# Feed-forward half: VectorE adds the first bias while it empties PSUM, ScalarE applies three layer norms, VectorE's order rearranged

## The diff under test

The bias matmul and its diagonal matrix are gone. VectorE empties each F1 buffer into a new SBUF buffer (upre, f32, two of them), multiplies by the token's scale and adds the bias, now kept in f32; GELU reads that buffer and TensorE waits for this unload instead of for GELU. For all three layer norms the step x * rstd - mean * rstd moves from VectorE to ScalarE (apply_x, apply_h, apply_f). VectorE's list is cut in smaller pieces and put in another order; b1x is loaded on SyncE's queue, not on GpSimd's.

```diff
@@ -162,11 +162,11 @@
     ln1b = sb2("ln1b", [128, D], F16)
     ln2w = sb2("ln2w", [128, HID], F16)
     ln2b = sb2("ln2b", [128, HID], F16)
-    b1x = sb2("b1x", [128, HID], BF16)
-    dsc = [sb2("dsc0", [128, 128], BF16), sb2("dsc1", [128, 128], BF16)]
+    b1x = sb2("b1x", [128, HID], F32)
     b2x = sb2("b2x", [128, D], F32)
     xq = sb2("xq", [128, 6 * D], F32)
     gel = [sb2("gel0", [128, HID], F16), sb2("gel1", [128, HID], F16)]
+    upre = [sb2("upre0", [128, 1024], F32), sb2("upre1", [128, 1024], F32)]
     qxfm = [sb2("qxfm0", [128, D], BF16), sb2("qxfm1", [128, D], BF16)]
     qhfm = sb2("qhfm", [128, HID], BF16)
     h1 = [sb2("h1a", [128, D], F16), sb2("h1b", [128, D], F16)]
@@ -266,6 +266,7 @@
...
@@ -277,6 +278,12 @@
...
 
@@ -426,6 +433,7 @@
 
         load_xq(0)
         load_xq(1)
+        q.dma_start(b1x[:], b1_d.broadcast_to([128, HID])).then_inc(bias_in, 16)
         q.dma_start(b2x[:], b2_d.broadcast_to([128, D])).then_inc(bias_in, 16)
         for j in range(4):
             load_w2(j)
@@ -511,7 +519,6 @@
         for (dst, row, width) in ((ln1w, 0, D), (ln1b, 1, D), (ln2w, 2, HID), (ln2b, 3, HID)):
             q.dma_start(dst[:], ln_d[row:row + 1, 0:width].broadcast_to([128, width])
                         ).then_inc(rows_in, 16)
-        q.dma_start(b1x[:], b1_d.broadcast_to([128, HID])).then_inc(rows_in, 16)
 
         for c in range(-1, NTT + 2):
             if c >= 2:
@@ -718,19 +725,15 @@
         def ffn1(c, j):
             n = 4 * c + j
             if n >= 2:
-                e.wait_ge(gel_done, n - 1)
+                e.wait_ge(u_ready, n - 1)
             if c == 0:
                 e.wait_ge(w1_in[j], 16)
-                e.wait_ge(rows_in, 5 * 16)
             for half in range(2):
                 for kc in range(8):
                     lo = kc * HID + j * 1024 + half * 512
                     i = e.matmul(F1[n % 2][:, half * 512:(half + 1) * 512],
                                  qxfm[c % 2][:, kc * 128:(kc + 1) * 128],
-                                 w1r[:, lo:lo + 512], start=(kc == 0), stop=False)
-                lo = j * 1024 + half * 512
-                i = e.matmul(F1[n % 2][:, half * 512:(half + 1) * 512], dsc[c % 2][:],
-                             b1x[:, lo:lo + 512], start=False, stop=True)
+                                 w1r[:, lo:lo + 512], start=(kc == 0), stop=(kc == 7))
             i.then_inc(f1_full, 1)
 
         def ffn2(d, b):
@@ -1013,8 +1016,8 @@
                 L.settle()
                 L.done(e.reciprocal(swcol[:], iswcol[:]), th_ready)
 
-        e.wait_ge(rows_in, 5 * 16)
-        e.wait_ge(bias_in, 16)
+        e.wait_ge(rows_in, 4 * 16)
+        e.wait_ge(bias_in, 2 * 16)
         for i in range(2):
             e.wait_ge(x2_st[i], 16 * (NTT // 2))
         L.settle()
@@ -1037,28 +1040,30 @@
                    v1_ready)
 
         def norm_in_b(c):
+            e.wait_ge(r1_ready, c + 1)
+            L.done(e.scalar_tensor_tensor(sm1[:, 2:3], mv1[:, 0:1], -1.0, sm1[:, 1:2],
+                                          ALU.mult, ALU.mult), n1_ready)
+
+        def norm_in_c(c):
             h = h1[c % 2]
-            e.wait_ge(r1_ready, c + 1)
-            step(e.scalar_tensor_tensor(sm1[:, 2:3], mv1[:, 0:1], -1.0, sm1[:, 1:2],
-                                        ALU.mult, ALU.mult))
-            if c >= 2:
-                e.wait_ge(t_full, qx_fill[c - 2])
-            L.settle()
-            step(e.tensor_scalar(h[:], xq[:, (c % 6) * D:(c % 6 + 1) * D], sm1[:, 1:2],
-                                 sm1[:, 2:3], ALU.mult, ALU.add))
-            L.settle()
+            e.wait_ge(hx_ready, c + 1)
             step(e.tensor_tensor(h[:], h[:], ln1w[:], ALU.mult))
             L.settle()
             step(e.tensor_tensor(h[:], h[:], ln1b[:], ALU.add))
             L.settle()
-            if c >= 2:
-                e.wait_ge(gel_done, 4 * (c - 1))
-            c1 = c1col[:, c % 2:c % 2 + 1]
-            scale_of(h, sm1[:, 4:6], c1, 0)
-            step(e.reciprocal(sm1[:, 6:7], c1))
-            L.settle()
-            step(e.tensor_scalar(dsc[c % 2][:], identb[:], sm1[:, 6:7], None, ALU.mult))
+            scale_of(h, sm1[:, 4:6], c1col[:, c % 2:c % 2 + 1], 0)
             L.done(e.tensor_scalar(h[:], h[:], sm1[:, 5:6], MAGIC, ALU.mult, ALU.add), qx_ready)
+
+        def unload(c, j):
+            n = 4 * c + j
+            e.wait_ge(f1_full, n + 1)
+            if n >= 2:
+                e.wait_ge(gel_done, n - 1)
+            if j == 0:
+                L.settle()
+            L.done(e.scalar_tensor_tensor(upre[n % 2][:], F1[n % 2][:], c1col[:, c % 2:c % 2 + 1],
+                                          b1x[:, j * 1024:(j + 1) * 1024], ALU.mult, ALU.add),
+                   u_ready)
 
         def norm_hidden(c):
             g = gel[c % 2]
@@ -1074,14 +1079,17 @@
             L.settle()
             L.done(e.tensor_tensor(sm2[:, 2:3], sm2[:, 1:2], sm2[:, 4:5], ALU.subtract), v2_ready)
             e.wait_ge(r2_ready, c + 1)
-            step(e.scalar_tensor_tensor(sm2[:, 5:6], sm2[:, 0:1], -1.0, sm2[:, 3:4],
-                                        ALU.mult, ALU.mult))
-            L.settle()
-            step(e.tensor_scalar(g[:], g[:], sm2[:, 3:4], sm2[:, 5:6], ALU.mult, ALU.add))
-            L.settle()
-            step(e.tensor_tensor(g[:], g[:], ln2w[:], ALU.mult))
-            L.settle()
-            step(e.tensor_tensor(g[:], g[:], ln2b[:], ALU.add))
+            L.done(e.scalar_tensor_tensor(sm2[:, 5:6], sm2[:, 0:1], -1.0, sm2[:, 3:4],
+                                          ALU.mult, ALU.mult), n2_ready)
+
+        def norm_hidden_b(c):
+            g = gel[c % 2]
+            for half in range(2):
+                cols = slice(half * 2048, (half + 1) * 2048)
+                e.wait_ge(gn_ready, 4 * c + 2 * half + 2)
+                step(e.tensor_tensor(g[:, cols], g[:, cols], ln2w[:, cols], ALU.mult))
+                L.settle()
+                step(e.tensor_tensor(g[:, cols], g[:, cols], ln2b[:, cols], ALU.add))
             L.settle()
             scale_of(g, sm2[:, 6:8], c2col[:, c % 2:c % 2 + 1], 1)
             for half in range(2):
@@ -1098,28 +1106,42 @@
             L.done(e.tensor_scalar(sm3[:, 0:1], mv3[:, 1:2], 1e-5, None, ALU.add), v3_ready)
 
         def norm_out_b(c):
+            e.wait_ge(r3_ready, c + 1)
+            L.done(e.scalar_tensor_tensor(sm3[:, 2:3], mv3[:, 0:1], -1.0, sm3[:, 1:2],
+                                          ALU.mult, ALU.mult), n3_ready)
+
+        def norm_out_c(c):
             xs = xq[:, (c % 6) * D:(c % 6 + 1) * D]
-            e.wait_ge(r3_ready, c + 1)
-            step(e.scalar_tensor_tensor(sm3[:, 2:3], mv3[:, 0:1], -1.0, sm3[:, 1:2],
-                                        ALU.mult, ALU.mult))
-            L.settle()
-            step(e.tensor_scalar(fout[:], fout[:], sm3[:, 1:2], sm3[:, 2:3], ALU.mult, ALU.add))
-            L.settle()
+            e.wait_ge(fn_ready, c + 1)
             L.done(e.tensor_tensor(xs, xs, fout[:], ALU.add), y_ready)
 
         norm_in_a(0)
         norm_in_b(0)
+        norm_in_c(0)
         for c in range(NTT + 2):
+            if c < NTT:
+                unload(c, 0)
             if c >= 2:
                 norm_out_a(c - 2)
+            if c < NTT:
+                unload(c, 1)
             if c >= 2:
                 norm_out_b(c - 2)
             if c + 1 < NTT:
                 norm_in_a(c + 1)
+            if c < NTT:
+                unload(c, 2)
             if c + 1 < NTT:
                 norm_in_b(c + 1)
+            if c >= 2:
+                norm_out_c(c - 2)
             if c < NTT:
+                unload(c, 3)
                 norm_hidden(c)
+            if c + 1 < NTT:
+                norm_in_c(c + 1)
+            if c < NTT:
+                norm_hidden_b(c)
 
     def scalar_program():
         e = nc.scalar
@@ -1316,13 +1338,11 @@
         def gelu(c, j):
             n = 4 * c + j
             blk = gel[c % 2][:, j * 1024:(j + 1) * 1024]
-            e.wait_ge(f1_full, n + 1)
-            e.wait_ge(qx_ready, c + 1)
+            e.wait_ge(u_ready, n + 1)
             if c >= 2:
                 e.wait_ge(t_full, qh_fill[4 * (c - 2) + j])
             s0 = (c % 2) * 4 + j
-            L.done(e.activation(blk, F1[n % 2][:], AF.Gelu, scale=c1col[:, c % 2:c % 2 + 1],
-                                accum_out=gsum[:, s0:s0 + 1]),
+            L.done(e.activation(blk, upre[n % 2][:], AF.Gelu, accum_out=gsum[:, s0:s0 + 1]),
                    gel_done)
             L.settle()
             L.done(e.activation(junk[:], blk, AF.Square, accum_out=gsq[:, s0:s0 + 1]), gsq_done)
@@ -1332,17 +1352,52 @@
                 e.wait_ge(f2_blk, 4 * (d - 1) + b + 1)
             unload_t(qhfm[:, b * 1024:(b + 1) * 1024], qh_fill[4 * d + b])
 
+        def apply_x(c):
+            e.wait_ge(n1_ready, c + 1)
+            if c >= 2:
+                e.wait_ge(t_full, qx_fill[c - 2])
```

(52 more changed lines are left out.)

## The program it belongs to

```python
def act_quant_fake(x):                       # per token
    scale = 127.0 / clip(max(abs(x)), EPS, None)
    return clip(round(x * scale), -128, 127) / scale
def weight_quant_fake(w):                    # per tensor
    scale = 1.0 / clip(mean(abs(w)), EPS, None)
    return clip(round(w * scale), -1, 1) / scale
def bitlinear(x, w, b):
    return act_quant_fake(x) @ weight_quant_fake(w).T + b

h   = layernorm(x, ln1_w, ln1_b)             # 1024 wide
h   = bitlinear(h, w1, b1)                   # 1024 -> 4096
h   = gelu(h)
h   = layernorm(h, ln2_w, ln2_b)             # 4096 wide
out = bitlinear(h, w2, b2)                   # 4096 -> 1024
x   = x + layernorm(out)
```

## The kernel as it stood

| before | |
|---|---|
| median of 3 runs | 2102.37 us (2093.17 to 2110.53) |
| profiled execution: own time, span | 2092.01 us, 2090.4 us |
| spans of the 8 cores | 2076.8 to 2090.4 us |
| busy, whole span: PE, VectorE, ScalarE, GpSimd | 82%, 67%, 51%, 13% |
| 1500 to 1980 us (480 us): PE, VectorE, ScalarE busy | 480.00, 373.77, 225.30 us |
| granted TensorE clock there | 1.00 |
| one tile on VectorE: eviction of F2 with its moments, L1095 to L1098 | 1715.02 to 1718.26 us |
| moments of the next input, L780 to L1036 | 1721.57 to 1723.43 us |
| input norm from L1050 to the rounding L1061 | 1725.41 to 1729.91 us |
| statistics of the hidden norm, L1067 to L1077 | 1731.24 to 1733.26 us |
| ScalarE: apply of 128x1024 f32 (L1141); unload of a transposed block (L1314) | 1241 ns; 1113 ns |
| landing after issue at the start of this half: ln2b; b1x | 31.9; 37.6 us |

### Profiler output for the unedited kernel

How to read it: one execution, slowest core, us unless ns; L and a number is a source line. 1 busy time by engine, 2 the same in 40 slices (tenths; PEclk the granted TensorE clock), 3 DMA queues, 4 the chain that set the end, 5 groups by cost and what they waited for, 6 DMA issues and landing times.

```text
span 2090.4 us, 33652 instructions; the slowest of 8 cores (2076.8 to 2090.4 us)
## 1 busy us (share of the span) xinstructions
PE 1712.2 (82%) x11058; PEld 931.8 (45%) x11058; DVE 1407.8 (67%) x2286; ACT 1075.1 (51%) x1842; POOL 266.6 (13%) x393
## 2 busy tenths in 40 slices
PE   0426888888877777886079999999999999999997
PEld 0224555555544444553034444444444444444443
DVE  3314777777677767775058777777787787787784
ACT  2325666666667767774044444544544544544542
POOL 0001222222222222221000000000000000000000
PEclk9868898888888888997589999999999999999998
DMA  7156777777566666773920110110110110100100
GB/s 238 66 141 193 222 231 225 231 224 226 173 209 205 201 211 181 218 230 121 195 65 21 41 41 21 41 41 21 41 41 21 41 35 27 41 31 31 41 11 31
DMA packets 98874, 241.91 MB, mean 116 GB/s; under 512 B 8720, under 2 KB 50832, under 8 KB 94224
## 3 DMA queue, kind: packets, MB, share of 16 engines
q1 hardware_dynamic: 76480, 160.58, 25.2%
q0 software_dynamic: 22224, 79.18, 13.0%
HBM read 200.93 MB, written 42.47 MB: 116 GB/s over the span
## 4 chain that ended last, share of the span: by engine, by line
PE 60%; DVE 14%; ACT 10%; issue 8%; DMA 6%; DVEq 1%; POOL 1%; SPq 0%; ACTq 0%; POOLq 0%
PE F L745 21%; PE F1a L728 11%; PE F1b L728 11%; PE KO L654 6%; ACT s_wst L1175 2%; DMA s_b1x<-b 2%; PE TPa L711 2%; PE TPb L711 2%; DMA s_xin<-x 2%; PE KO L556 1%; PE F1a L732 1%; PE F1b L732 1%; ACT s_ksq L1155 1%; PE QBa L571 1%; DVE s_Ab L876 1%
## 5 line engine op out<-in xcount | busy, mean ns | idle before, releaser
L745 PE MATMUL F<-s_w2r,s_qhfm 128*128 128x512 fp8e4 x2048 | 464.6, 381 | 0.5 <-ACT s_qhfm L1314 0.5
L745 PEld LDWEIGHTS F<-s_w2r,s_qhfm 128*128 128x128 bf16 x2048 | 195.4, 98 | 214.3 <-issue 3.2
L728 PE MATMUL F1a<-s_w1r,s_qxfm 128*128 128x512 fp8e4 x1024 | 246.1, 384 | 5.0 <-ACT s_qxfm L1314 5.0
L728 PE MATMUL F1b<-s_w1r,s_qxfm 128*128 128x512 fp8e4 x1024 | 242.0, 379 | 0.0
L1324 ACT ACTIVATE s_gel<-F1a,s_c1col 128x1024 f16<-128x1024 f32 x64 | 71.0, 1110 | 197.9 <-PE F1a L732 197.9
L654 PE MATMUL KO<-s_wo,s_Yfm 128*128 128x512 bf16 x512 | 169.1, 504 | 3.7 <-ACT s_Yfm L1240 2.9
L1213 ACT ACTIVATE s_E<-s_E,s_ebias 128x128 f32<-128x128 f32 x512 | 156.2, 388 | 24.9 <-POOL s_E L462 24.7
L728 PEld LDWEIGHTS F1a<-s_w1r,s_qxfm 128*128 128x128 bf16 x1024 | 101.0, 99 | 128.9 <-issue 10.8
L728 PEld LDWEIGHTS F1b<-s_w1r,s_qxfm 128*128 128x128 bf16 x1024 | 98.8, 98 | 113.6
L1025 DVE TENSOR_REDUCE s_sm<-s_gel 128x1 f32<-128x4096 f16 x32 | 141.4, 4420 | 3.5
L1328 ACT ACTIVATE s_junk<-s_gel 128x1024 f16<-128x1024 f16 x128 | 135.3, 1057 | 11.7
(11 more groups left out here) (180 smaller groups left out, 3037.3 us busy)
## 6 DMA issues: line engine op xcount, KB each, us to landing
s_E<-lts SPq DMA_DIRECT2D x32, 1024.0 KB, 7.9
s_wst<-w1T POOLq DMA_DIRECT2D x64, 512.0 KB, 6.8
s_wst<-w2T POOLq DMA_DIRECT2D x64, 512.0 KB, 6.2
s_xin<-x SPq DMA_DIRECT2D x32, 512.0 KB, 6.8
s_Pb<-pts SPq DMA_DIRECT2D x64, 256.0 KB, 8.8
s_xres<-x SPq DMA_DIRECT2D x32, 512.0 KB, 4.5
x2s<-s_xres SPq DMA_DIRECT2D x32, 512.0 KB, 5.5
s_xq<-x2s SPq DMA_DIRECT2D x32, 512.0 KB, 4.1
```

The source lines that it names most:

```text
L728: i = e.matmul(F1[n % 2][:, half * 512:(half + 1) * 512], qxfm[c % 2][:, kc * 128:(kc + 1) * 128], w1r[:, lo:lo + 512], start=(kc == 0), s ...
L745: i = e.matmul(F2[:, eh * 512:(eh + 1) * 512], qhfm[:, kc * 128:(kc + 1) * 128], w2r[:, kc * D + eh * 512:kc * D + (eh + 1) * 512], start= ...
```

## A guess before measuring

The prediction took a ring through VectorE and ScalarE, about 36 us a tile, as the bound: about 30 tiles paying 4.4 us each, 132 us, less 6 at the start, gave 2225 us, range 2160 to 2265; slower 0.90.

## On the chip

The edit cost 5.8% of the run time.

The changed kernel takes 2217.09 us (median of 4 runs, 2212.69 to 2218.41) against 2097.77 us before. The ratio is 1.0577, with a 95% interval of 1.0547 to 1.0607: slower by some 119 us. In some executions one die shows a lower granted clock and the time is some per cent longer; the times and ratios of the experiments leave these out. The profiled execution took 2217.47 us, with a span of 2215.9 us.

What follows compares the result with a forecast made beforehand.

Steps and rivals of the forecast that it cites:

- the ring: Feed-forward half: the first unload of tile c+1 waits behind tile c's whole hidden norm; 35.7 us, about 36 with hand-offs.
- two unloads with the eviction of F2 between them: VectorE's piece of the ring: unload, F2 eviction, second unload at 1.36 + 3.24 + 1.36 = 6.0 us.
- ScalarE's stretch to the last square: ScalarE in order: three GELU and square pairs, two applies, two transposed unloads; with gaps 12.2 us.
- statistics and power: Piece of the ring for the hidden norm's statistics, which need its fourth block: 2.1 us.
- rest of the input norm: What remains of the input norm, counted as a piece of the ring: 4.0 us.
- rest of the hidden norm: What remains of the hidden norm, from 1703.58 to 1715.02 in the trace of before: 11.4 us.
- wait some 6 us per tile: TensorE in the feed-forward half would wait beside the ring, some 6 us per tile.
- The price taken for the unload: VectorE's emptying of PSUM, priced as the F2 eviction: 1.28 us and a gap.
- About 30 tiles at 4.4 us: Loss in the feed-forward half: about 30 tiles pay 4.4 us each, 132 us.
- less 6 at the start: Start gate of the feed-forward half would open about 6 us sooner, at ln2b's landing instead of b1x's.
- the strongest way to be wrong: If the ring overlaps better, TensorE stays the limit at 29.9 us a tile, ending near 2043 us; faster given 0.06.

## Looking back

### Why the prediction was right

**The main cause.** VectorE's unload of the first-matrix PSUM buffers stands in VectorE's list behind the hidden norm of the tile before. That ties VectorE and ScalarE into a ring of 35.15 us per tile (mean of 29), with TensorE waiting beside it, where TensorE alone had set 31.6. The kernel before with the unload alone took 2221.42 us in its one run and 35.60 us a tile, and the changed kernel without the unload, with the bias matmul back, went back to 31.67 us a tile and 2113.14 us. Against the changed kernel's 2217.09 us and the 2097.77 before, that is most of the loss from one part.

**It is the order that costs.** The same instructions, with unloads put closer together and ScalarE's applies moved later, took 2115.66 us: 101 us less, and 32.06 us a tile. No engine was overloaded: in 480 us of the changed kernel's steady stretch TensorE was busy for 419, VectorE for 362 and ScalarE for 281.

**The ring, term by term.** The forecast went round the ring with durations from the trace of before and came to 35.7 us, about 36 with hand-offs. The trace after gives, for the same pieces: two unloads with the eviction of F2 between them 6.1 us (forecast 6.0), ScalarE's stretch to the last square 11.3 (12.2), statistics and power 2.3 (2.1), rest of the input norm 3.9 (4.0), rest of the hidden norm 11.8 (11.4); together 35.4. That is one of the longer tiles; in the one before it, of 35.05 us, the statistics took 2.0 and the rest was the same. Only ScalarE's stretch was off by much: neighbouring instructions of that engine overlap by about 0.1 us each where I had put gaps, and GELU took 1.05 us where I had reckoned with 1.11. TensorE, forecast to wait some 6 us per tile, was idle for 4.5. The price taken for the unload, that of the F2 eviction (both read f32 from PSUM and add an f32 row), was exact: 1.28 us.

**One late unload is not the cost; the ring behind it is.** In the trace after, the first buffer of a tile was full at 1651.99 us, and its unload began at 1655.89, after the rounding of the hidden norm that stands before it in the list. The Trainium skill ("PSUM — Partial Sum Buffer", section "Engine vs sequencer instructions") states that the queues of ScalarE, VectorE and GpSimd are strictly first in, first out; the trace agrees, with those 3.9 us in which data was ready and the instruction was not begun. Before, GELU on ScalarE emptied the buffer, so TensorE could run on while VectorE normed. But with the unloads and applies only rearranged, the first unload came just as late (3.91 us after its buffer was full) and TensorE waited just as long for it (1.89 us, against 1.88), and the tile was down to 32.06 us. What that order took away lies behind the first unload: from its end to the statistics it took 12.9 us and not 16.1.

**The sum.** About 30 tiles at 4.4 us, less 6 at the start, made 2225 us. Between the two profiled cores, whose spans differ by 125.5 us, the mean tile cost 3.56 us more (35.15 against 31.59), 103 us over 29 tiles. The 6 us at the start are not shown: the last load landed 5.1 us sooner after its issue on the profiled core, but over the eight cores of each execution the landing took 28.9 to 37.6 us before and 26.5 to 34.0 after, and in the kernel without the unload, where the bias load was the last one again, 32.3 on the profiled core. The changed kernel issued its last load 9.2 us later (1015.05 against 1005.87), and the first matmul of the half came at 1059.13 us against 1055.14 before. The two ends, which the forecast put at nothing, cost some 18 us: from the first matmul to the first eviction of F2 70.94 us against 59.55, and from the thirtieth eviction to the last 56.57 against 50.06. So the tile was forecast too long and the ends too short, and the two partly cancel. The result is 119 us more than before, at 2217 us, 8 below the forecast: the ring was understood, but that the time came so close is in part luck.

**What became of the gain.** The forecast said that TensorE alone would need 29.9 us a tile without the bias matmuls, worth 55 us, and named 2043 us as the strongest way to be wrong. Left out of the kernel before, they are worth just that: 2039.76 us, ratio 0.9733, and 29.86 us a tile with TensorE never idle. Left out of the changed kernel with its unload taken out as well, they were worth 3 us (2110.08 against 2113.14): even without the unload, the norms on VectorE and ScalarE's list make a ring of 31.67 us in the mean, as long as the tile with the bias matmuls. So the saving of TensorE's time is real; the changed kernel hides it behind a longer ring, and behind that stands a second one. What moving the applies saved on VectorE bought little in this order: with the unload alone a mean tile took 35.60 us, with unload and applies 35.15.

**What stays open.** The costs at the ends of the stage were read from traces, not isolated by a run: in the changed kernel without the unload, the second tile's matmuls start 7 us later after the first's than before (29.4 against 22.4 us). The rearranged kernel moved unloads and applies together, so what each list gave is not told apart.

### What to carry to other kernels

Work taken off the limiting engine helps only if the list that receives it can take it at the right moment: add up the ring from the new instruction, in list order over all engines and back to itself, with durations from the trace, and compare it with the limiting engine's tile. An unload that stands behind a long piece of work comes late (3.9 us here), but that alone did not decide: the sum round the ring did. And take a period from many tiles, since one tile in three here was 0.2 to 0.35 us longer than the rest. When a change with little added work makes a kernel slower, rearrange the lists before giving up the change: here order alone gave back 101 of 119 us.

### What the runs showed of the hardware

ScalarE's cost fits the number of operands per partition (columns of one value for each partition), which I had not reckoned with. For 128x1024 elements in the steady stretch, an apply with both a scale and a bias column took 1.23 us, and GELU after the change and the square, with neither, 1.05 and 1.06. GELU before, with a scale column, took 1.11, but it also read PSUM and not SBUF, so that difference is not the column's alone. The Trainium skill ("ScalarE: Activation LUTs", section "What ACT_TABLE_LOAD costs") states some 93 ns for each such pointer operand, and as much overlap between neighbours; the trace agrees in size for the apply over the plain GELU (two operands, 0.18 us), and an apply of 1.23 us that began at 1664.27 was followed after 1.13. VectorE had done the same apply in 0.81 us from f32 to f16, and in 1.35 us for 4096 elements of f16, where ScalarE needs four of 1.23: an apply moved to ScalarE takes more time there than it gives back on VectorE.
